# Feed-forward weights by single-pass Hadamard products, butterflies moved into the first token group, and work moved at the stage borders

**Trace summary.** The page is one execution under the profiler, slowest core; times in us unless marked ns, Lnnn a source line. Parts: engine busy times, 40 slices in busy tenths (PEclk is TensorE's granted clock), DMA queues, the critical chain, the costliest instruction groups (busy, mean ns, idle before and its releaser), DMA issues. The chain is left out here.

```text
span 1771.4 us, 49900 instructions
## 1 busy us (share of the span) xinstructions
PE 1640.7 (93%) x18426; PEld 1348.5 (76%) x18426; DVE 1180.0 (67%) x2552; ACT 1062.9 (60%) x2335; POOL 492.6 (28%) x493
## 2 busy tenths in 40 slices
PE   3798998978999999699999999999999999899998
PEld 2677777755888888578888888888888888778565
DVE  5678777747434443577777778777787778766333
ACT  3689888843222222377777777777777777566122
POOL 2577767724000000111111111111111111126566
PEclk9799999978999999799999999999999999999999
DMA  6000000013000000320000000000000000023442
GB/s 173 8 8 6 7 6 6 6 54 143 1 0 0 0 0 1 117 72 17 13 9 15 15 15 9 13 15 15 15 7 15 15 15 14 3 60 131 135 121 79
DMA packets 68039, 59.82 MB, mean 34 GB/s; under 512 B 16763, under 2 KB 63999, under 8 KB 67329
## 3 DMA queue, kind: packets, MB, share of 16 engines
q1 hardware_dynamic: 62688, 46.26, 9.0%
q0 software_dynamic: 5280, 12.61, 2.2%
HBM read 42.03 MB, written 18.65 MB: 34 GB/s over the span
## 5 line engine op out<-in xcount | busy, mean ns | idle before, releaser
L1466 POOL TENSOR_TENSOR c_pn<-c_prob,c_rden 128x256 f32<-128x256 f32 x128 | 78.6, 614 | 645.0 <-DVE c_rden L1412 645.0
L1283 PE MATMUL c_b_out<-c_wm,c_pc 128*128 128x256 f32 x1536 | 215.3, 289 | 0.1
L1391 DVE TENSOR_REDUCE c_ssq<-c_sq 128x4 f32<-128x512 f32 x256 | 169.5, 680 | 53.0 <-ACT c_sq L1322 44.2
L1233 PE MATMUL c_b_q<-c_wq,c_xT 128*128 128x512 f32 x768 | 202.7, 399 | 0.0
L1283 PEld LDWEIGHTS c_b_out<-c_wm,c_pc 128*128 128x128 f32 x1536 | 189.8, 188 | 11.8 <-issue 0.2
L1233 PEld LDWEIGHTS c_b_q<-c_wq,c_xT 128*128 128x128 f32 x768 | 145.9, 190 | 35.7
L644 POOL TENSOR_TENSOR a_probT<-a_probT_f,a_probT 128x1024 f16<-128x1024 f32 x64 | 136.2, 2128 | 76.9 <-ACT a_probT L429 74.7
L868 ACT ACTIVATE b_sg<-b_gate 128x512 f32<-128x512 f32 x64 | 38.3, 599 | 191.8 <-PE b_gate L806 191.7
L1335 ACT ACTIVATE c_qkT<-c_b_t,c_gain 128x512 f32<-128x512 f32 x128 | 88.0, 688 | 107.7 <-PE c_b_t L1244 107.7
L1244 PE MATMUL c_b_t<-ident_sb,c_qk 128*128 128x128 f32 x1024 | 134.5, 274 | 5.4 <-DVE c_qk L1396 5.2
L1227 PE MATMUL c_b_k<-c_wk,c_xT 128*128 128x512 f32 x384 | 122.4, 427 | 2.2 <-POOL c_xT L1461 2.2
(11 more groups left out here) (294 smaller groups left out, 4110.9 us busy)
## 6 DMA issues: line engine op xcount, KB each, us to landing
expert_rows_in<-blank_row SPq DMA_DIRECT2D x39, 128.5 KB, 2.8
d_ring<-expert_rows_in SPq DMA_DIRECT2D x39, 128.5 KB, 2.2
x_sb<-in_x SPq DMA_DIRECT2D x4, 1024.0 KB, 9.1
c_ctx_k<-in_ctx SPq DMA_DIRECT2D x64, 64.0 KB, 2.3
token_base<-x_sb SPq DMA_DIRECT2D x8, 512.0 KB, 3.0
a_ctx<-in_ctx SPq DMA_DIRECT2D x32, 64.0 KB, 1.8
next_weights<-in_L_xattn_Wo SPq DMA_DIRECT2D x1, 2048.0 KB, 8.1
next_weights<-in_L_xattn_Wq SPq DMA_DIRECT2D x1, 2048.0 KB, 11.7
```

The lines of the kernel that those rows point to most:

```text
L1233: mm = pe.matmul(b_q[:, :], xT[a][:, k * P:(k + 1) * P], wq[b][:, k, cols], start=(m == 0), stop=(m == 3 * KD - 1))
L1283: mm = pe.matmul(b_out[:, 0:D], pc[a][:, ch.c % 2, h, :], wm[b][:, ch.c * CH + h, :], start=(ch.c == 0 and h == 0 and m == 0), stop=(ch.c ...
L1391: dve.tensor_reduce(ssq[:, i * CH:(i + 1) * CH], sq[:, i, :].rearrange("p (h d) -> p h d", d=HD1), AX.X, ALU.add).then_inc(s["ssq_done"], 1)
```

**Timings so far.**

| what | value |
|---|---|
| median of three runs | 1773.14 us |
| the profiled execution's own time | 1773.19 us |
| its span in the profile | 1771.4 us |
| TensorE matmuls busy | 1640.7 us (93%) |
| VectorE busy | 1180.0 us (67%) |
| ScalarE busy | 1062.9 us (60%) |
| GpSimd busy | 492.6 us (28%) |
| mean granted TensorE clock | 0.961 of full speed |
| first attention: first tile's work to last residual | about 30 to 382 us |
| feed-forward stage | about 385 to 718 us |

**Computes.**

```python
x = x + xattn0(layernorm(x), ctx, pos, pos, Wq, Wkv, Wout, bout)   # 32 heads of 8, axial rope
x = x + ffn0(layernorm(x), ...)
x = x + xattn1(layernorm(x), ctx, ...)                             # 16 heads of 128, rms norm
x = x + experts1(layernorm(x), ...)                                # 8 experts, top 1, and a shared one

def ffn0(x):                       # 256 -> 1024 -> 256
    x = fwht(x * SU_ug) / SCALE    # fwht: normalised Walsh-Hadamard transform
    up = x @ W_up.T * (Wscale_ug[:1024] * SCALE)
    gate = x @ W_gate.T * (Wscale_ug[1024:] * SCALE)
    h = fwht(silu(gate) * up * SU_dp) / SCALE
    return h @ W_down.T * (Wscale_dp * SCALE)
```

**Modification.** In the first attention, the transposes of the inputs of tile t+2 move from the odd half-step into the even one, between the transposes of an output and the scores, and the out projection moves ahead of the values' product. At the end of the first two stages 28 of the 32 `bn_aggr` move into work before the end. In the feed-forward preparation the transposed gate and up weights are split into a high and a low half (ScalarE, VectorE), and each Hadamard product is two single-pass products in place of one in float32. The gate and up products are scaled one after the other; the butterflies, the down weights' scaling and their high and low parts move into the first token group. In the second attention's preparation the split of the query weights is done ahead of the rest, and GpSimd's low part of the key weights waits for it.

```diff
 first attention, TensorE
                 if real(t - 3):
                     transpose_output(t - 3, 1 - slot)
+                if real(t + 2):
+                    transpose_inputs(t + 2, slot)
                 both_scores(t, 0, t - 1, 1)
+                if real(t - 3):
+                    project_output(t - 3)
                 if real(t - 2):
                     weigh_values(t - 2, slot, 1)
-                if real(t - 3):
-                    project_output(t - 3)
...
             def odd(t, slot):
...
-                if real(t + 2):
-                    transpose_inputs(t + 2, slot)
 first attention, VectorE
+            def early_statistics(i):
+                dve.wait_ge(s["stat_done"], EARLY)
+                for t in range(i * EARLY // 2, (i + 1) * EARLY // 2):
+                    dve.bn_aggr(mv[:, t, :], stats[:, t, :]).then_inc(s["mv_done"], 1)
...
+                if isinstance(t, int) and T <= t < T + 2:
+                    early_statistics(t - T)
...
-            for t in range(T):
+            for t in range(EARLY, T):
                 dve.bn_aggr(mv[:, t, :], stats[:, t, :]).then_inc(s["mv_done"], 1)
 feed-forward, TensorE
                 for k in range(KD):
-                    mm = pe.matmul(banks[n][:, :], (had_neg if k and kc else had)[:, :], wT[:, k, c * BANK:(c + 1) * BANK], start=(k == 0), stop=(k == KD - 1))
+                    for part in range(2):
+                        mm = pe.matmul(banks[n][:, :], (had_neg if k and kc else had)[:, :], wT[part][:, k, c * BANK:(c + 1) * BANK],
+                                       start=(k == 0 and part == 0), stop=(k == KD - 1 and part == 1))
...
                 if is_first(g):
-                    have(pe, s["wH_scaled"], W_BANKS)
+                    have(pe, s["wH_scaled"], KD)
 feed-forward, ScalarE
-                act.copy(wT[:, k, at:at + BANK], banks[n][:, :]).then_inc(s["wT_used"], 1)
+                act.copy(wT[0][:, k, at:at + BANK], banks[n][:, :]).then_inc(s["wT_high"], 1)
...
+                    if is_first(g) and f >= 7:
+                        for d in range(4 * (f - 7), 4 * (f - 6)):
+                            high_down(d)
...
-            high_down()
 feed-forward, VectorE
+            for n in range(W_BANKS):
...
+                have(dve, s["wT_high"], n + 1)
+                dve.tensor_tensor(wT[1][:, k, at:at + BANK], banks[n][:, :], wT[0][:, k, at:at + BANK].bitcast(F32), ALU.subtract).then_inc(s["wT_used"], 1)
...
+            for n in range(W_BANKS):
+                scale_up_gate(n)
...
+                    if is_first(g) and f < 6:
+                        butterfly(f)
+                    if is_first(g) and f in (6, 7):
...
+                        for d in range(4 * (f - 6), 4 * (f - 5)):
+                            scale_down(d)
+                    if isinstance(g, int) and g == G - 1 and f < FT:
+                        early_statistics(f)
...
-            for t in range(T):
+            for t in range(EARLY, T):
 second attention, ScalarE
+                for k in range(KD):
+                    act.copy(wq[0][:, k, :], wq_raw[:, k, :]).then_inc(s["wq_high"], 1)
                 act.copy(wk[0][:, :], wk_raw[:, :]).then_inc(s["wk_high"], 1)
-                act.copy(wq[0][:, 0, :], wq_raw[:, 0, :]).then_inc(s["wq_high"], 1)
                 for n in range(MB):
-                    if n == MB // 2:
-                        act.copy(wq[0][:, 1, :], wq_raw[:, 1, :]).then_inc(s["wq_high"], 1)
 second attention, VectorE
-                low_queries(0)
+                for k in range(KD):
+                    low_queries(k)
                 for n in range(MB):
-                    if n == MB // 2 + 1:
-                        low_queries(1)
 second attention, GpSimd
+                pool.wait_ge(s["wq_split"], KD)
                 pool.wait_ge(s["wk_high"], 1)
                 pool.tensor_tensor(wk[1][:, :], wk_raw[:, :], wk[0][:, :].bitcast(F32), ALU.subtract).then_inc(s["wk_split"], 1)
```

More of the change, by code:

```diff
@@ L155, in attention0 @@
         AHEAD, BEHIND = 3, 3
+        EARLY = T - 4
         @block.sync
@@ L685, in ffn0 @@
         sb, ps, sem = mem.sb, mem.ps, mem.sem
-        had = sb("b_had", [P, P])
-        had_neg = sb("b_had_neg", [P, P])
+        had = sb("b_had", [P, P], F32R)
+        had_neg = sb("b_had_neg", [P, P], F32R)
         raw = shared["next"]
         w_raw = raw[:, 0, :].rearrange("p (n f c) -> p n f c", n=2, c=D)
-        wT = raw[:, 1, :].rearrange("p (k n) -> p k n", k=KD)
         w_hi = sb("b_w_hi", [P, KD, 2 * INTER], F32R)
@@ L710, in ffn0 @@
         hT_lo = sb("b_hT_lo", [P, FT, GTOK], F32R)
+        wT = [tile[:, :, :].rearrange("p (k c) n -> p k (c n)", k=KD) for tile in (hT_hi, hT_lo)]
+        had_raw = sg[:, 0, 0:P]
         b_x = [ps(f"b_x{k}") for k in range(KD)]
@@ L716, in ffn0 @@
         banks = b_x + b_gate + b_up + b_down
-        names = ("d_in", "had_in", "c_in", "c2_in", "neg_set", "wT_done", "wT_used", "wH_done", "wH_scaled", "w_high", "w_split",
+        names = ("d_in", "had_in", "c_in", "c2_in", "neg_set", "wT_done", "wT_high", "wT_used", "wH_done", "wH_scaled", "w_high", "w_split",
                  "dT_done", "dT_used", "dH_done", "dH_used", "fly", "d_scaled", "d_high", "d_split", "rstd_done",
@@ L722, in ffn0 @@
         s = {n: sem("b_" + n) for n in names}
+        EARLY = T - GT
         W_BANKS = 2 * KD * 2
@@ L728, in _ @@
         def _(sp):
-            sp.dma_start(had[:, :], io["hadamard"]).then_inc(s["had_in"], 16)
+            sp.dma_start(had_raw, io["hadamard"]).then_inc(s["had_in"], 16)
             sp.dma_start(d_raw[:, :, :], io["L0_ffn_W_down"].rearrange("(k p) f -> p k f", p=P)).then_inc(s["d_in"], 16)
@@ L768, in _ @@
                 mm.then_inc(s["dT_done"], 1)
-            pe.wait_ge(s["had_in"], 16)
-            pe.wait_ge(s["neg_set"], 1)
+            pe.wait_ge(s["neg_set"], 2)
             pe.wait_ge(s["wT_used"], W_BANKS)
@@ L773, in _ @@
                 have(pe, s["dT_used"], n + 1)
-                pe.matmul(banks[4 + n][:, :], had[:, :], dT[:, 2 * n:2 * n + 2, :], start=True, stop=True).then_inc(s["dH_done"], 1)
+                pe.matmul(banks[4 + n][:, :], had[:, :].bitcast(F32), dT[:, 2 * n:2 * n + 2, :], start=True, stop=True).then_inc(s["dH_done"], 1)
             for n in range(W_BANKS):
@@ L851, in _, with high_down @@
                 act.copy(w_hi[:, kc, cols], w_sc[:, kc, cols]).then_inc(s["w_high"], 1)
[L852 to L855, removed]
+            def high_down(f):
+                have(act, s["d_scaled"], f + 1)
+                act.copy(d_hi[:, f, :], dT[:, f, :]).then_inc(s["d_high"], 1)
             def high_tokens(g):
@@ L892, in _ @@
             dve.wait_ge(s["had_in"], 16)
-            dve.tensor_scalar(had_neg[:, :], had[:, :], -1.0, None, ALU.mult).then_inc(s["neg_set"], 1)
+            dve.tensor_copy(had[:, :], had_raw).then_inc(s["neg_set"], 1)
+            dve.tensor_scalar(had_neg[:, :], had_raw, -1.0, None, ALU.mult).then_inc(s["neg_set"], 1)
+            for n in range(W_BANKS):
+                src, k, half = n // 4, n // 2 % 2, n % 2
+                have(dve, s["wT_high"], n + 1)
+                at = src * INTER + half * BANK
+                dve.tensor_tensor(wT[1][:, k, at:at + BANK], banks[n][:, :], wT[0][:, k, at:at + BANK].bitcast(F32), ALU.subtract).then_inc(s["wT_used"], 1)
             dve.wait_ge(s["rstd_done"], 2)
@@ L913, in _, with butterfly @@
             dve.wait_ge(s["dH_used"], D_BANKS)
-            for r in range(3):
+            dve.wait_ge(s["c2_in"], 16 * 2)
+            dve.tensor_scalar(sign_dp[:, :], sign_dp[:, :], 1 / np.sqrt(INTER), None, ALU.mult).then_inc(s["sign_set"], 1)
+            for n in range(W_BANKS):
+                scale_up_gate(n)
+            def butterfly(step):
+                r, i = step // 2, step % 2
                 w = 1 << r
@@ L917, in _ @@
                 dst = dH[:, 1 - r % 2, :, :].rearrange("p (u two w) d -> p u two (w d)", two=2, w=w)
[L918 to L925, removed]
+                have(dve, s["fly"], 2 * r)
+                dve.tensor_tensor(dst[:, :, i], src[:, :, 0], src[:, :, 1], (ALU.add, ALU.subtract)[i]).then_inc(s["fly"], 1)
             def scale_down(f):
@@ L929, in scale_down @@
                                          op0=ALU.mult, op1=ALU.mult).then_inc(s["d_scaled"], 1)
[L931 to L934, removed]
             def low_tokens(g):
@@ L939, in low_tokens, with early_statistics @@
                     dve.tensor_tensor(xT_lo[:, k, :], b_x[k][:, :], xT_hi[:, k, :].bitcast(F32), ALU.subtract).then_inc(s["xT_split"], 1)
+            def early_statistics(f):
+                if f == 0:
+                    dve.wait_ge(s["stat_done"], EARLY)
+                for t in range(min(GT * f, EARLY), min(GT * (f + 1), EARLY)):
+                    dve.bn_aggr(mv[:, t, :], stats[:, t, :]).then_inc(s["mv_done"], 1)
             def hidden(g):
@@ L948, in hidden @@
```

(10 more changed lines are left out.)

**Outcome.** Run time stayed within half a per cent, down by 0.29%.

The changed kernel took 1767.26 us (median of 20 runs, 1763.14 to 1770.38) against 1772.44 us before (20 runs): a ratio of 0.9971, 95% interval 0.9963 to 0.9979, or 5.2 us less. The forecast was 1755 us.

What follows compares the result with a forecast made beforehand. In the first attention TensorE and ScalarE were taken as nearly full, the tile being ScalarE's at full clock. Gains of 9 + 3.9 + 3 + 2.5, about 18 us, gave 1755 us, range 1739 to 1769.

Steps and rivals of the forecast that it cites:

- the forecast for the first attention: First attention: transposes put into TensorE's wait and the projection moved ahead break up the thin stretch; 9 us gained.
- Its way to a slower kernel: First attention: a second thin stretch in the odd half-step drops the clock in every tile; 1783 us, chance of slower 0.09.
- The clock: First attention: TensorE's clock drops cost about 1.45 us each, about 13 drops, 19 us; half of them go.
- The borders: Both stage borders: 28 of 32 row aggregates leave the chain, 1.9 us each, 3.9 us gained.
- The feed-forward preparation: Feed-forward weights: GpSimd's eight low halves become the limit, first gate matmul about 7 us earlier; net 3 us.
- what is given back: First feed-forward token group: first down projection waits for late VectorE and GpSimd work; about 4 us lost, some by low clock.
- The second attention's preparation: Second attention's preparation: VectorE's two normalisations no longer collide with GpSimd, whose own work comes later; 2.5 us gained.
- the forecast terms: Outside the first attention: borders 3.9 us, feed-forward preparation net 3 us, second attention's preparation 2.5 us.
- its largest term: First attention: half of TensorE's clock drops gone, 9 us gained.

**Why the prediction was wrong: right direction, less than a third of the size.**

**The main cause.** In the first attention, moving the out projection ahead of the values' product makes ScalarE, which is nearly full there (busy for about 10.5 of 11 us at full clock before), wait 0.93 us in each tile for the probability buffer that this product reads: 24.3 us of waits in 26 tiles, 1.1 before. That wait ate what the clock gave. With the projection put back behind the product, and all else of the change kept, the kernel took 1746.76 us; with the changed order and a second set of probability buffers, 1747.41 us; as changed, 1767.26 us. The wait cost about 20 us.

**The step that failed** is the forecast for the first attention, 9 us faster. It said that at full clock the tile is ScalarE's, so that moving TensorE's work gains nothing by itself. That was right, and it was not taken further: running the projection first was put at no cost, and on an engine this full a new wait is paid for the most part. A tile at full clock took 9.5 to 9.7 us before and 10.3 us in the changed kernel. The values' product releases a buffer to ScalarE (`high_probs` waits for `o_done`), and a product that ends about 1 us later holds that buffer 1 us longer. The prediction looked at what TensorE waits for and not at who waits for TensorE. Its way to a slower kernel, a clock that falls in every tile, was not what happened either.

**The clock** went the way that was forecast, and further. TensorE's clock fell to half for a few microseconds in about every second tile before. The prediction priced 13 such falls at 1.45 us each (a tile with one took 11.03 us and the next, without, 9.58), 19 us in all, and counted half as gone; the trace of before has 11 of them between 77 and 352 us, which is 16 us at that price. With both moves of TensorE's work undone (the input transposes and the projection), and the rest of the change kept, the kernel took 1763.07 us and the clock fell ten times between 110 and 319 us. With only the transposes moved it took 1746.76 us and the clock stayed at 1.00 (2.4 GHz) through that part: 16.3 us by the medians, about the price of all the falls. So the first attention stood to gain about 16 us and lost 20: by the medians of 1767.26 and 1763.07 us both moves together cost 4 us.

**The borders** were right: taking 28 of 32 row aggregates out of the end of two stages was forecast at 3.9 us, and it gave 1.8 us at each by the traces.

**The feed-forward preparation** was right in its mechanism: GpSimd's low halves of the weights became what the first gate matmul waits for (4.28 us). Seven microseconds were forecast up to that matmul, and 10.1 measured. GpSimd's eight low halves took 1.25 us each and not the 1.3 to 2 us of before, when most of them ran beside VectorE's butterflies; TensorE's Hadamard products took 8.0 us in place of 13.9. No run takes one of these parts alone, so how the 10.1 us divide is not shown. Of what is given back, 4 us were forecast and 5.6 measured: the first down projection waits 6.46 us for GpSimd's low parts of the down weights, where it waited 1.43 us for VectorE before, and TensorE then restarts at 1.2 GHz. Net 4.5 us against 3.

**The second attention's preparation** gave 4.9 us against 2.5. Two normalisations took 4.67 us beside a GpSimd subtraction and 0.73 us with that subtraction moved behind them. The Trainium skill, "SBUF — State Buffer", section "Who interferes with whom", says that a VectorE instruction of this kind and a GpSimd instruction can contend for one pair of ports, and that the one that comes first holds the pair until it ends. The trace agrees: before, the subtraction ran from 722.59 to 727.14 us, and the two normalisations, begun at 722.95, ended at 727.62. The forecast took something off because GpSimd's work comes later; that price did not show, as the subtraction ended at 732.05 us and VectorE's last product of the preparation at 732.08. About 1.1 us more came ahead of the normalisations, in no term of the forecast: the first sixteen weight transposes took TensorE 1.94 us in place of 3.51, at a granted clock of 1.00 in place of 0.54.

Without the first attention the forecast terms add up to 9.4 us, and the kernel with only those parts of the change took 9.7 us less than before by the medians (13 us by the traces of the kernels before and after). By the medians the whole miss, some 18 us forecast and 5.2 measured, lies in the first attention: 9 us of gain expected, 4 us of loss found (8 by the traces). That 1767.26 us still lies inside the range given, 1739 to 1769 us, is owed to the width of the range: its largest term had the wrong sign.

**What to carry to other kernels.**

Before an instruction is moved back on an engine with slack, list who waits for it, also for the buffers that it frees: if one of them is the full engine of that stage, the delay is paid in each round, here with some 0.7 us in each tile. And when a move brings less than its trace promised, look for a new wait on the busiest engine first; a second buffer tells a wait from the cost of the order itself.

**What the runs showed of the hardware.**

The same row of TensorE's work was followed by a fall of the clock in one tile and by none in the next. In the kernel before, TensorE waited 0.62 us up to 204.59 us and 0.81 us up to 215.62 us, and each time ran the small score matmuls, the values' product and then the out projection. The first projection ran for the most part at a granted clock of 0.50 (1.2 GHz), the second at 1.00 (2.4 GHz):

```profile
206.46 1.95 PE L333 MATMUL b_vo<-a_wout,a_attnT 128*128 128x256 f32 x4
...
217.35 1.13 PE L333 MATMUL b_vo<-a_wout,a_attnT 128*128 128x256 f32 x4
```

What tells the two apart is not shown. Moving work into this stretch made the falls rare: between 110 and 319 us the traces have eight of them in the kernel before and ten with both moves undone, two with both moves made, and none with the transposes alone moved, with the projection alone moved (one just before, between 99 and 110 us), or with both moved and a second set of probability buffers. The Trainium skill, "TensorE: Matmul & The Clock Gate", section "What's actually happening", says that the clock is set by how busy the engine has been recently; no run here separates that from the order of the work.
